# Rotary products that read PSUM with scaled tables, contexts copied a round at a time, and a new order of side work

### What is the reference?

```python
x = x + xattn(layernorm(x), ctx_4096, Wq, bq, Wk, bk)
x = x + attn(layernorm(x), scales_q, scales_k, scales_v, scales_o, qw_q, qw_k, qw_v, qw_o)
x = x + ffn(layernorm(x), w_gate, w_up, w_down)

def dequant_matmul(x, qw, scales):            # GS = 128 rows share one scale
    return x @ ((qw - 8) * repeat(scales, GS, axis=0))
def attn(h, ...):                             # NH, NKV, HD = 32, 8, 128, s = 32
    q, k, v = (dequant_matmul(h, qw, scales) for each of q, k, v)
    q, k = (t * cos + rotate_half(t) * sin for t in (q, k))
    scores = q @ k.T / sqrt(HD), causal
    return dequant_matmul(softmax(scores) @ v, qw_o, scales_o)
def ffn(x, w_gate, w_up, w_down):             # I = 1376
    mx_linear(silu(mx_linear(x, w_gate)) * mx_linear(x, w_up), w_down)
# mx_linear rounds x to fp6 and w to fp4, with one exponent for 32 elements
```

### What does the change do?

Key and query units are no longer copied out. For each of them two ScalarE operations make a table of its own, the cosines and sines times the unit's last scale, before the projection starts; VectorE's product reads the PSUM bank and that table, and its end frees the bank. The products come one step earlier in VectorE's order. Values are copied as before. The contexts in a round's two banks are copied, and their low parts formed, by one operation each in place of two. The tables of constants put zero points, sizes, roundings, scores, softmaxes and contexts at other steps and heads, more heads are scaled by ScalarE, and loads of pieces and chunks wait for other events. Some buffers have other places.

```diff
...
@@ -192,10 +189,13 @@
         S1, S2 = a.take([2 * NT * P]), a.take([2 * NT * P])
         PT = a.take([2, 2, NT, REP * S])
         CX = a.take([2, NH, TOK], F16, 2)
-
-
-
-        a = Space(region, KC * TOK, REGION)
+        assert a.at >= head_end
+        OT = Space(region, a.at, REGION).take([KC, TOK])
+        RT = a.take([5 * PAIRS, 2, 2, S])
+
+
+
+        a = Space(region, 0, REGION)
         WG = a.take([2, KC, FC * P], BF16, 2)
         WD = a.take([FC, D], BF16, 2)
...
@@ -263,6 +263,10 @@
             p, t = divmod(u, 6)
             return 5 * p + (0 if t == 0 else t - 1)
 
+        def wait_released(eng, u):
+
+            eng.wait_ge(h_free[u % BANKS], u // BANKS + 1)
+
         def piece(i):
             return WR[:, i % SLOTS]
@@ -273,10 +277,14 @@
 
         O_BANK = ((0, 1), (2, 7))
 
-        def context_view(z, p, j):
+        def context_view(z, p, r):
 
             h = 2 * REP * p
-            return CX[:, z, h:h + 2 * REP].rearrange("p r (q j i) -> p r q j i", q=NT, j=QB)[:, :, :, j]
+            return CX[:, z, h:h + 2 * REP].rearrange("p r (q j i) -> p j (r q) i", q=NT, j=QB)[:, len(C_BANK) * r:len(C_BANK) * (r + 1)]
+
+        def context_banks():
+
+            return ps[:, C_BANK[0]:C_BANK[-1] + 1].rearrange("p j (h i) -> p j h i", i=S)
 
         def sequences(r):
@@ -294,29 +302,30 @@
 
 
         PAIR_STEPS = UNITS // PAIRS
-        TURN_V_STEP, SCORES_STEP, TURN_KEY_STEP = 8, (10, 11), 7
-        SOFTMAX_1_STEP, EXP_STEP, SOFTMAX_2_STEP = 12, 14, 15
-        CONTEXT_STEP, HIGH_STEP, LOW_STEP = (18, 21), (18, 21), (19, 22)
-        SCORES_HEAD = {4: 3}
-        CONTEXT_HEAD = {1: (1, 1), 3: (2, 0), 7: (2, 1), 12: (3, 0), 17: (3, 1)}
-        SOFTMAX_1_HEAD, EXP_HEAD, SOFTMAX_2_HEAD = {5: 3}, {7: 3}, {8: 3}
-        POINT_STEP = {3: 2, 4: 3, 6: 4, 8: 5, 10: 6, 12: 7, 14: 8, 16: 9, 18: 10, 20: 11, 22: 12, 23: 13, 25: 14}
-
-        LOAD_UNIT = {**{2 * i - 5: i for i in range(4, 13)}, 20: 13, 21: 14, 22: 15, 23: 16}
-        POINT_HEAD = {2: 15, 7: 16, 14: 17, 18: 18, 23: 19}
-
-
-
-
-        FF_SIZE_STEP = {1: 4, 2: 5, 6: 6, 7: 7, 13: 8, 15: 9, 21: 10, 23: 11}
-
-        FF_PART_STEP = {2: (2, (0,)), 3: (2, (1, 2)), 4: (2, (3,)), 5: (2, (4, 5)), 6: (2, (6,)),
-                        8: (3, (0,)), 9: (3, (1, 2)), 10: (3, (3,)), 11: (3, (4, 5)), 13: (3, (6,)),
-                        16: (4, (0,)), 17: (4, (1,)), 19: (4, (2,)), 22: (4, (3,)), 25: (4, (4,))}
-        FF_PART_HEAD = {2: (4, (5,)), 4: (4, (6,)), 6: (5, (0,)), 9: (5, (1,)), 11: (5, (2,)), 13: (5, (3,)), 15: (5, (4,)), 17: (5, (5,)), 20: (5, (6,))}
-
-
-        SCALAR_HEADS = (0, 1, 2, 3, 4, 5, 6, 7, 8, 9, 11, 12, 13, 15, 17, 18, 20, 22, 24)
+        TURN_V_STEP, SCORES_STEP, TURN_KEY_STEP = 8, (10, 11), 8
+        SOFTMAX_1_STEP, EXP_STEP, SOFTMAX_2_STEP = 11, 12, 15
+        CONTEXT_STEP, HIGH_STEP, LOW_STEP = (19, 21), (19, 22), (20, 23)
+        SCORES_HEAD = {10: 3}
+        CONTEXT_HEAD = {3: (1, 1), 8: (2, 0), 12: (2, 1), 18: (3, 0), 22: (3, 1)}
+        SOFTMAX_1_HEAD, EXP_HEAD, SOFTMAX_2_HEAD = {10: 3}, {13: 3}, {13: 3}
+        POINT_STEP = {4: (2,), 5: (3,), 7: (4,), 9: (5,), 10: (6,), 13: (7,), 14: (8, 9), 15: (10,), 20: (11, 12), 25: (13,)}
+
+        LOAD_UNIT = {4: (4, 5), 6: (6, 7, 8), 7: (9,), 10: (10,), 11: (11,), 16: (12,), 19: (13,), 21: (14, 15, 16)}
+        POINT_HEAD = {0: (14,), 1: (15,), 5: (16,), 14: (17,), 17: (18, 19)}
+
+
+
+
+        FF_SIZE_STEP = {2: (4, 5), 10: (6,), 11: (7,), 17: (8,), 25: (9,)}
+        FF_SIZE_HEAD = {10: (10, 11)}
+
+        FF_PART_STEP = {3: ((2, 0),), 4: ((2, 1), (2, 2)), 8: ((2, 3), (2, 4)), 9: ((2, 5), (2, 6)), 11: ((3, 0),), 13: ((3, 1),), 18: ((3, 2),),
+                        20: ((3, 3),)}
+        FF_PART_HEAD = {0: ((3, 4),), 2: ((3, 5),), 3: ((3, 6), (4, 0)), 7: ((4, 1),), 9: ((4, 2), (4, 3)), 12: ((4, 4),), 14: ((4, 5), (4, 6)),
+                        15: ((5, 0),), 18: ((5, 1),), 22: ((5, 2), (5, 3), (5, 4), (5, 5)), 23: ((5, 6),)}
+
+
+        SCALAR_HEADS = (0, 1, 2, 3, 4, 5, 6, 7, 9, 10, 11, 12, 13, 14, 15, 16, 17, 18, 19, 20, 22, 23, 24, 25, 26, 27, 28)
 
         def by_blocks(ap):
@@ -385,10 +394,13 @@
             load_ff(5)
             sp.wait_ge(piece_in[2], 16)
             load_ff(6)
+            sp.wait_ge(piece_in[4], 16)
             load_ff(7)
-            sp.wait_ge(piece_in[5], 16)
-            for c in range(8, NFF):
-                load_ff(c)
+            load_ff(8)
+            sp.wait_ge(piece_in[3], 32)
+            load_ff(9)
+            load_ff(10)
+            load_ff(11)
             sp.wait_ge(s_done, NT * PAIRS)
             for c in range(NFF):
...
@@ -513,7 +525,7 @@
 
             def scores(p, q):
                 pe.wait_ge(k_turned, p + 1)
-                pe.wait_ge(rope_mul, 5 * p + 5)
+                wait_released(pe, PAIR_STEPS * p + 5)
                 pe.wait_ge(v_ready, p + 1)
                 if p >= 1:
                     pe.wait_ge(s_step, 6 * p - 5)
@@ -533,7 +545,7 @@
 
                 pe.wait_ge(p_ready, p + 1)
                 pe.wait_ge(v_ready, p + 1)
-                wait(pe, c_lo, QB * p + len(C_BANK) * r)
+                wait(pe, c_lo, ROUNDS * p + r)
                 for kv in range(2):
                     for q in range(NT):
                         for j in sequences(r):
@@ -564,7 +576,7 @@
 
                 i = QKV_PIECES + h // 4
                 pe.wait_ge(piece_ready[i % SLOTS], i // SLOTS + 1)
-                pe.wait_ge(c_lo, QB * (h // (2 * REP)) + QB)
+                pe.wait_ge(c_lo, ROUNDS * (h // (2 * REP)) + ROUNDS)
                 for n in range(KC):
                     bank, k = O_BANK[h % 2][n // 2], n // 2
@@ -844,23 +856,23 @@
 
             def rope_products(u):
 
-                b, n, m = u % BANKS, u // BANKS, rope_no(u)
+                b, n = u % BANKS, u // BANKS
                 what, p, r = kind(u)
-                v.wait_ge(h_free[b], n + 1)
+                v.wait_ge(h_done[b], KC * n + KC)
                 if what == "k":
                     wait(v, k_turned, p)
+                    v.wait_ge(tables_ready, 10 * PAIRS)
+                    dst = U.rearrange("p o h (b i) -> p o h b i", i=S)
                 else:
                     wait(v, s_done, NT * (p - 1))
-                src = TB[:, m % 3].rearrange("p h (b i) -> p h b i", i=S).unsqueeze(1).to_broadcast([P, 2, 2, B, S])
-                if what == "k":
-                    dst = U.rearrange("p o h (b i) -> p o h b i", i=S)
-                else:
                     dst = QR[:, p % 2].rearrange("p o h (b r i) -> p o h b r i", b=B, r=REP)[:, :, :, :, r]
-                v.tensor_tensor(dst, src, turns.unsqueeze(3).to_broadcast([P, 2, 2, B, S]), ALU.mult).then_inc(rope_mul, 1)
+                src = ps[:, PROJECT_BANK[b]].rearrange("p (h b i) -> p h b i", h=2, i=S).unsqueeze(1).to_broadcast([P, 2, 2, B, S])
+                turns = RT[:, rope_no(u)].unsqueeze(3).to_broadcast([P, 2, 2, B, S])
+                v.tensor_tensor(dst, src, turns, ALU.mult).then_inc(h_free[b], 1)
 
             def turn_key(p):
 
-                v.wait_ge(rope_mul, 5 * p + 1)
+                wait_released(v, PAIR_STEPS * p)
                 wait(v, s_done, NT * p)
                 for z in range(2):
                     ins = v.tensor_tensor(KR[:, z], U[:, 0, z], U[:, 1, 1 - z], ALU.add)
@@ -892,13 +904,13 @@
                 v.transpose(PT[:, p % 2].rearrange("p k q c -> p (k q c)"), S1).then_inc(p_ready, 1)
 
             def context_low(p, r):
-                for j in sequences(r):
-                    v.wait_ge(c_hi, QB * p + j + 1)
-                    v.tensor_tensor(context_view(1, p, j), context_bank(j), context_view(0, p, j), ALU.subtract).then_inc(c_lo, 1)
+                v.wait_ge(c_hi, ROUNDS * p + r + 1)
+                v.tensor_tensor(context_view(1, p, r), context_banks(), context_view(0, p, r), ALU.subtract).then_inc(c_lo, 1)
 
             for s in range(STEPS):
-                if s >= KC and kind(s - KC)[0] != "v":
-                    rope_products(s - KC)
+                u = s - KC + 1
+                if 0 <= u < UNITS and kind(u)[0] != "v":
+                    rope_products(u)
                 for pair in range(PAIRS):
                     since = s - PAIR_STEPS * pair
...
@@ -1022,12 +1029,22 @@
                 act.activation(FT[:, c % 2 * FF_CHUNK:(c % 2 + 1) * FF_CHUNK], FA[:, c % FF_SLOTS].bitcast(BF16).rearrange("p (n h) -> p n h", h=2)[:, :, 1],
                                ACT.Abs, scale=FF_UP).then_inc(ff_size, 1)
 
+            def turn_tables(p):
+
+                act.wait_ge(ratios_ready, 1)
+                for u in (PAIR_STEPS * p + t for t in (0, 2, 3, 4, 5)):
+                    for h in range(2):
+                        act.activation(RT[:, rope_no(u), :, h], turns[:, :, h], ACT.Identity,
+                                       scale=SQ[:, KC - 1, 2 * u + h:2 * u + h + 1]).then_inc(tables_ready, 1)
+
             for T in range(NT):
                 act.wait_ge(xt_done, T + 1)
```

(74 more changed lines are left out.)

### What did one profiled run look like?

The page is one execution under the profiler, slowest core; times in us unless marked ns, Lnnn a source line. Parts: engine busy times, 40 slices in busy tenths (PEclk is TensorE's granted clock), DMA queues, the critical chain, the costliest instruction groups (busy, mean ns, idle before and its releaser), DMA issues.

```text
span 235.9 us, 4285 instructions; the slowest of 8 cores (229.4 to 235.9 us)
## 1 busy us (share of the span) xinstructions
PE 176.5 (75%) x1667; PEld 112.1 (48%) x1667; DVE 188.2 (80%) x279; ACT 156.8 (66%) x375; POOL 26.0 (11%) x41
## 2 busy tenths in 40 slices
PE   0329898599767856976797877649968789999852
PEld 0218684113335534744474555537836557544320
DVE  0899882736619999999999997896699895798991
ACT  2331621201399999999999999874899799653420
POOL 0200000030011000000000102000000000022860
PEclk9999999855997999999999999995999999999999
DMA  6989999959989989479526895980799406000002
GB/s 148 255 273 299 326 320 313 308 183 142 271 126 172 253 129 285 77 120 300 94 44 106 115 149 90 149 157 3 129 204 185 101 9 116 0 0 3 0 0 90
DMA packets 27587, 35.64 MB, mean 151 GB/s; under 512 B 18472, under 2 KB 18856, under 8 KB 27568
## 3 DMA queue, kind: packets, MB, share of 16 engines
q1 hardware_dynamic: 24688, 24.89, 38.3%
q0 software_dynamic: 2880, 10.49, 27.9%
HBM read 41.01 MB, written 0.52 MB: 176 GB/s over the span
## 4 chain that ended last, share of the span: by engine, by line
DVE 42%; PE 19%; SPq 16%; ACT 9%; DMA 6%; issue 5%; POOL 1%; POOLq 1%; DVEq 0%; ACTq 0%
SPq L359 7%; DVE region L859 6%; DMA region<-ctx 6%; PE ps L576 6%; PE ps L472 5%; DVE FI L718 4%; ACT ps L1069 4%; DVE WR L755 4%; SPq L361 3%; DVE region L897 3%; DVE FM L711 3%; SPq L349 2%; DVE XN L859 2%; DVE FM L727 2%; PE ps L527 2%
## 5 line engine op out<-in xcount | busy, mean ns | idle before, releaser
L499 PE MATMUL ps<-lnT,WR 128*128 128x256 f16 x384 | 54.9, 280 | 22.6 <-ACT ps L1069 18.0
L1069 ACT ACTIVATE ps<-ps,RQ 128x256 f32<-128x256 f32 x144 | 58.8, 581 | 3.4 <-PE ps L499 3.2
L499 PEld LDWEIGHTS ps<-lnT,WR 128*128 128x128 f16 x384 | 33.2, 100 | 43.0 <-ACT ps L1069 35.9
L1129 ACT ACTIVATE ps<-ps,RO 128x256 f32<-128x256 f32 x98 | 37.3, 573 | 4.8 <-PE ps L576 4.6
L576 PE MATMUL ps<-region,WR 128*128 128x256 f16 x256 | 33.5, 277 | 5.1 <-ACT ps L1129 2.9
L576 PEld LDWEIGHTS ps<-region,WR 128*128 128x128 f16 x256 | 23.1, 99 | 14.4 <-issue 8.1
L1188 POOL DMA_DIRECT2D WR<-pieces x20 | 11.3, 563 | 125.8 <-PE ps L499 75.7
L1084 ACT ACTIVATE region<-ps,SQ 128x256 f32<-128x256 f32 x48 | 23.4, 616 | 0.7 <-PE ps L499 0.7
L859 DVE TENSOR_TENSOR region<-region,CT 128x1024 f32<-128x1024 f32 x16 | 19.4, 1219 | 1.1 <-ACT region L1084 1.1
L718 DVE TENSOR_TENSOR FI<-FA,FI 128x1408 f16<-128x1408 f32 x12 | 19.1, 1617 | 0.0
L1022 ACT ACTIVATE FT<-FA 128x1408 bf16<-128x1408 bf16 x12 | 17.6, 1465 | 0.7 <-DMA FA<-ff 0.7
(11 more groups left out here) (118 smaller groups left out, 262.1 us busy)
## 6 DMA issues: line engine op xcount, KB each, us to landing
WR<-pieces POOLq DMA_DIRECT2D x20, 512.0 KB, 6.8
FA<-ff SPq DMA_DIRECT2D x12, 704.0 KB, 8.8
region<-ctx_t SPq DMA_DIRECT2D x8, 514.0 KB, 18.3
region<-ctx SPq DMA_DIRECT2D x8, 512.0 KB, 16.5
WR<-wq_t SPq DMA_DIRECT2D x1, 1024.0 KB, 12.8
WR<-wk SPq DMA_DIRECT2D x1, 1024.0 KB, 14.9
X<-x SPq DMA_DIRECT2D x1, 512.0 KB, 5.1
out<-region SPq DMA_DIRECT2D x2, 256.0 KB, 2.5
```

Of the source, the lines that this page charges most:

```text
L499: mm = pe.matmul(ps[:, PROJECT_BANK[b], m * TOK:(m + 1) * TOK], w, lnT[:, z, g], start=(g == 0 and m == 0 and z == 0), stop=(z == 1), skip ...
L1069: ins = act.activation(at, at, ACT.Identity, scale=RQ[:, g, 2 * u + m:2 * u + m + 1])
L1129: ins = act.activation(at, at, ACT.Identity, scale=RO[:, h, n:n + 1])
```

### How long did it take before?

| | |
|---|---|
| time, median of 3 | 236.64 us (236.35 to 236.89) |
| the profiled execution | 237.7 us, span of its slowest core 235.9 us |
| spans of the eight cores | 229.4 to 235.9 us |
| busy, of the span | PE 75%, DVE 80%, ACT 66%, POOL 11% |
| the chain that ended last | DVE 42%, PE 19%, SP's queue 16%, ACT 9%, DMA 6% |

### What was predicted before the run?

ScalarE and VectorE were taken to bound the first part, with some slack in the second. Parts of 95 and 46 us were to become 79 and 56, together 135 against 141, giving 229.8 us, range 224.5 to 234.5.

### Faster or slower?

The kernel now needs 5.7% less time.

The change took 223.58 us (median of 4, 223.22 to 224.90) against 236.76 us (236.35 to 239.13) for the kernel before: a ratio of 0.9434, 95% interval 0.9361 to 0.9507, or about 13 us less. The profiled execution took 223.79 us; its cores span 217.0 to 222.0 us. Some executions are slower, with a lower granted clock on the cores of a die or over 1.5% above the kernel's fastest, and medians and ratios of times leave them out.

A forecast was written before the change was run, and what follows sets the result against it.

The forecast's parts named there:

- The second half of the trade: Second part: with work moved in, ScalarE 53 us and VectorE 46 us; 56 us expected in place of 46.
- Both engines bound the projection stage: First 95 us: ScalarE busy 91.9 us and VectorE 87.1 us, so both element engines bound this part.
- The size of the copies: Projection: removing the copies of 20 key and query units takes 19.5 us from ScalarE, 40/48 of 23.4.
- first part: The 95 us from 62 us on: ScalarE falls to 64, VectorE to 71, TensorE 70; 79 us expected.
- No dearer product: Projection: rotary products keep their size, 19.4 us for sixteen, and are no dearer from PSUM.
- the bank's release: Projection: a bank is freed only by a VectorE product, queued behind softmax and roundings of 1.6 us.
- the feared rival: Projection: bank waits hold TensorE 0.5 us more in each of 20 units, giving 239.8 us; chance of slower 0.08.
- The step that failed: Both parts: from engine sums of 64, 71, 70 and 53, 46 us to expected lengths of 79 and 56 us.
- The last line: Whole kernel: 135 us against 141 for the two parts, other stages unchanged, so 229.8 us predicted.
- A cut in the wrong place: From 62 to 203 us: projection taken as the first 95 us, the summing of heads as the next 46.
- The merged contexts: Context copies: merging them saves about 1 us on each of ScalarE and VectorE.
- The ends: Before 62 and after 203 us: stages stay, if weight transposes end before the gate products; table scalings use idle time.

### Why the time fell by 13 us and the prediction said 7

**The main cause.** Before, the projection stage of 89.5 us had two engines that were both nearly full, ScalarE with 85.8 us of work and VectorE with 81.2 us. The change takes 16.4 us from the one (above all the copies of key and query units) and 13.3 us from the other (above all weight roundings, moved behind the stage), and it places the rest of the side work anew. The stage fell to 74.4 us and the kernel to 223.6 us. No part does it alone:

| kernel | projection stage | output stage | time, us |
|---|---|---|---|
| before | 89.5 | 49.0 | 236.8 |
| new code, every table and load of before | 85.4 | 50.4 | 233.6 |
| the same with roundings, sizes and scaled heads of the change | 80.2 | 61.4 | 238.7 |
| the change | 74.4 | 51.9 | 223.6 |
| the change with the copies put back | 83.3 | 53.2 | 236.2 |
| the change with roundings, sizes and loads put back | 89.5 | 48.7 | 236.0 |

Stages are medians over the cores (cores 0 to 3 in the row of 238.7 us); beside the four variants the kernel before took 237.5 to 237.8 us. Read downwards, the new code gives 4 us of the stage, the later roundings and sizes 5 us, and the new places of softmaxes, contexts, zero points and loads 6 us, these last at nearly the same work of both engines. Taken in another order the shares differ, as the last two rows show. Which of the new places matter was not tried, but for the loads: with these alone put back, seven of eight cores had a stage of 72.5 to 77.6 us and one of 82.5 us. TensorE's granted clock in the stage also rose, from 0.91 to 0.98 over the cores to 0.98 to 1.00; what that gave was not measured by itself.

**The second half of the trade.** The roundings went into the output stage, where VectorE's work rose from 42.3 to 50.4 us. That the stage stayed at 51.9 us (before 49.0) needed two things. With the eight heads that ScalarE took over given back to VectorE, the output stage took 68.4 us and the kernel 240.6 us, slower than before the change. With the new roundings and scalings, but the rest at its old places, the stage took 61.4 us.

**Both engines bound the projection stage: right, but not the whole of it.** The prediction said so from busy times of 91.9 and 87.1 of 95 us. Putting back the work of either cost 9 us of the stage or more. But the stage also hung on the order: with both engines relieved and the other places old it still took 80.2 us.

**The size of the copies: too large.** The prediction took 19.5 us from ScalarE, 40/48 of the group's 23.4 us. Putting the copies back cost ScalarE 12.8 us in the stage, for 38 of the 40. This did not move the forecast, as VectorE with 71 us was the fullest engine of its first part. Neighbouring ScalarE instructions overlap, and a group's busy time counts the overlap with other groups: in the 95 us the groups of scalings, copies and sizes alone add up to 58.8 + 23.4 + 12.1 = 94.3 us, where the engine was busy 91.9 us with these and four groups more.

**No dearer product, and the bank's release: right in the sum, and the feared rival was real.** A product from PSUM took 1216 ns against 1219 from SBUF. As the strongest way to a slower time the prediction named that a bank is freed only by a product queued behind softmax and roundings, with 10 us. In the new code with the old order TensorE did wait 9.7 us for such products, though the kernel was still 4 us faster than before. In the change the weight loads wait 1.9 us for query products and 1.0 us for key products, and matmuls hardly at all. The Trainium skill, in "PSUM — Partial Sum Buffer", section "Engine vs sequencer instructions", says that the queues of ScalarE and VectorE are strict FIFO (first in, first out). The trace agrees: with eight scalings given back to VectorE, TensorE lost 17.5 us to four scalings behind roundings. In "VectorE: DVE Perf Modes", section "The perf-mode tier table", the Trainium skill puts a two-tensor fp32 operation at one element a cycle from SBUF and from PSUM alike. The 1219 and 1216 ns agree that there is no difference.

**The step that failed: from the sums of work to the lengths of the stages.** The prediction summed 64 + 53 = 117 us of work for ScalarE and 71 + 46 = 117 us for VectorE, measured 121.6 and 118.3 us. To these sums it added time for hand-offs, by judgement and from no row: it gave the first stage 79 us, 8 above its fullest engine (VectorE, 71), and the second 56 us, 3 above ScalarE's 53. Measured on the slowest core, the first took 75.8 us, 6.4 above its fullest engine (ScalarE, 69.4), and the second 52.4 us, 0.1 above ScalarE's 52.3. Together 128.2 us against 135 predicted, 6.8 us less: 4.5 us because hand-offs took 6.5 us and not 11, and 2.3 us because the fullest engines had 121.7 us of work and not 124. Taken from the 230.6 us that its lengths give (below), the 6.8 us lead to 223.8 us, so this is all of the miss; it puts the time just below the range's lower end of 224.5 us. Nearly equal engines need not lose time at their hand-offs if the order is fitted to them. That it was fitted could not be read from the sums: with the other places old the same work took 80.2 and 61.4 us, and with eight scalings given back to VectorE the second stage took 68.4 us.

**The last line does not follow from the lengths.** Stages of 135 us in place of 141 take 6 us from 236.6 us and give 230.6 us; the prediction says 229.8 us and leaves the other 0.8 us unexplained. This moved it towards the measured time, without a reason.

**A cut in the wrong place.** The prediction parted the stages at 157 us, though the last projection matmul of that core starts at 150.3 us. So its "95 us" was an 89 us stage and its "46 us" a 52 us one. Its lengths of 79 and 56 us mean 10 us less and 4 us more against the true stages; on the slowest core it was 13.2 us less and 0.5 us more. The sum of the two was not touched by the cut.

**The merged contexts: hardly anything.** The prediction gave them 1 us on each engine. Sixteen low parts took VectorE 10.2 us before, the eight larger ones 9.8 us after; the copies of the contexts took ScalarE 9.4 us both times. They were not tried by themselves.

**The ends: right.** The projection begins at 59.8 us where it began at 59.5 (medians), so the 40 table scalings found idle time, and the first gate product still follows the last output matmul by 9.3 us.

### What carries over to other kernels?

When two engines are both nearly full in a stage, price a change by what it takes from each, and do not count on the gain of one alone: here the stage fell by 4 to 6 us with one relieved, or by nothing in a badly fitting order, by 9 us with both relieved in the old order, and by 15 us with both relieved and the order fitted. In an in-order queue it is not the sum of work that decides but what stands in front of the operation that another engine waits for: eight scalings given to an engine full of long roundings cost 16.5 us, while that engine itself stood idle for 12 us of the longer stage. Cut the stages where their first and last instructions are before setting their lengths, and take an engine's relief from its busy time with and without the work, not from the group's own busy time.

### What was not expected of the hardware?

ScalarE's copies of 128x256 fp32 showed a mean of 616 ns each and 23.4 us for 48 as a group, but the 38 of them that lie in the projection stage added only 12.8 us to the engine's busy time, 0.34 us each: neighbours overlap. The small table scalings of 128x64 took 333 ns each and 20 of them in a row 4.87 us, 0.24 us each. In the output stage of the change ScalarE was busy 52.27 of 52.40 us, and all eight cores had the same length of that stage, 51.9 us, where before they ranged from 47.7 to 51.4 us.
